# A macaron layer on eight cores: products of zeros ahead of TensorE's waits in six places

**Profiler page.** How to read it: one execution, slowest core, us unless ns; L and a number is a source line. 1 busy time by engine, 2 the same in 40 slices (tenths; PEclk the granted TensorE clock), 3 DMA queues, 4 the chain that set the end, 5 groups by cost and what they waited for, 6 DMA issues and landing times. The chain is left out here.

```text
span 2072.7 us, 88356 instructions; the slowest of 8 cores (2061.8 to 2072.7 us)
## 1 busy us (share of the span) xinstructions
PE 1969.4 (95%) x32727; PEld 1687.9 (81%) x32727; DVE 1771.3 (85%) x4304; ACT 1674.3 (81%) x3218; POOL 1735.5 (84%) x2196
## 2 busy tenths in 40 slices
PE   5999999999999999999999999999999789897887
PEld 3788888888888888888888888888886567776776
DVE  4999899998999999999999999999973679777884
ACT  3798888898889989889988988898984368776774
POOL 5899888998889989899889998899970489877873
PEclk8999999999999999999999999999998999999998
DMA  6111212112121121211212112211210021121110
GB/s 170 38 43 48 74 41 61 51 41 74 47 63 43 42 81 38 64 51 42 74 47 63 43 42 81 59 43 51 69 42 23 1 61 40 54 83 60 48 50 25
DMA packets 70220, 112.52 MB, mean 54 GB/s; under 512 B 10043, under 2 KB 39619, under 8 KB 68390
## 3 DMA queue, kind: packets, MB, share of 16 engines
q1 hardware_dynamic: 69798, 106.87, 18.1%
HBM read 46.93 MB, written 0.13 MB: 23 GB/s over the span
## 5 line engine op out<-in xcount | busy, mean ns | idle before, releaser
L1252 POOL TENSOR_TENSOR qk<-raw,scratch 128x512 f32<-128x512 f32 x468 | 599.6, 1282 | 55.1 <-PE bank L349 39.1
L1291 POOL TENSOR_TENSOR qk<-qk,inv 128x512 f32<-128x512 f32 x468 | 479.3, 1046 | 0.2 <-POOL inv L1279 0.2
L638 ACT ACTIVATE scratch<-bank 128x512 f32<-128x512 f32 x468 | 268.0, 595 | 164.5 <-PE bank L339 144.9
L337 PE MATMUL bank<-w_hi,x_hi 128*128 128x512 f32 x702 | 333.2, 475 | 18.9 <-issue 7.6
L938 DVE TENSOR_TENSOR scratch<-bank,tab 128x256 f32<-128x256 f32 x936 | 345.7, 411 | 3.6 <-POOL tab L1238 1.0
L947 DVE TENSOR_REDUCE sums<-scratch 128x8 f32<-128x512 f32 x468 | 317.3, 680 | 12.4 <-ACT scratch L638 8.9
L928 DVE TENSOR_TENSOR raw<-bank,tab 128x512 f32<-128x512 f32 x468 | 318.5, 683 | 0.4 <-ACT scratch L638 0.3
L1297 POOL TENSOR_TENSOR scratch<-scratch,rinv 128x512 f32<-128x512 f32 x234 | 243.1, 1043 | 74.2 <-DVE rinv L970 45.7
L627 ACT ACT_TABLE_LOAD x230 | 295.1, 1283 | 6.6 <-issue 2.5
L349 PE MATMUL bank<-identf,qk 128*128 128x128 f32 x1872 | 285.6, 278 | 14.1 <-POOL qk L1291 6.8
L696 ACT ACTIVATE pT<-bank 64x512 f32<-64x512 f32 x468 | 276.4, 591 | 9.2 <-PE bank L349 3.9
(11 more groups left out here) (157 smaller groups left out, 3676.6 us busy)
## 6 DMA issues: line engine op xcount, KB each, us to landing
v_area<-v_area SPq DMA_DIRECT2D x234, 192.0 KB, 3.2
wraw<-w_qkv_dram SPq DMA_DIRECT2D x11, 1536.0 KB, 8.0
v_area<-v_area SPq DMA_DIRECT2D x105, 128.0 KB, 2.3
trig_sb<-trig_dram SPq DMA_DIRECT2D x96, 128.0 KB, 3.1
wo<-w_o_dram SPq DMA_DIRECT2D x12, 512.0 KB, 4.6
w<-w_dram SPq DMA_DIRECT2D x12, 341.0 KB
w<-w_dram SPq DMA_DIRECT2D x12, 128.0 KB
xm<-x_t_dram SPq DMA_DIRECT2D x4, 256.0 KB, 7.5
```

Of the source, the lines that this page charges most:

```text
L337: nc.tensor.matmul(out[:, :], hi, w_part(w_hi, a.L, k), start=True, stop=False)
L1252: nc.gpsimd.tensor_tensor(qk[:, i, :], cosp[:, i, :], sinp[:, i, :], ALU.add).then_inc(rope_done[i], 1)
L1291: nc.gpsimd.tensor_tensor(heads(qk[:, i, :]), heads(qk[:, i, :]), per_head(rnorm[:, i, :]), ALU.mult).then_inc(norm_done[i], 1)
```

**Old kernel.**

| what | before |
|---|---|
| median of 3 runs | 2075.59 us |
| the profiled execution: its time, its span | 2074.47 us, 2072.7 us |
| spans of the eight cores | 2061.8 to 2072.7 us |
| PE, DVE, POOL, ACT busy (core 0) | 95%, 85%, 84%, 81% |
| granted clock, 20:25, 25:30, 30:35 us | 0.86, 0.50, 0.62 |
| granted clock, 40:50, 50:60, 60:80 us | 0.67, 0.84, 0.97 |
| granted clock, 100:150 us (PE busy 50.00 of 50) | 1.00 |
| granted clock, 1565:1570, 1570:1580, 1580:1585 us | 0.64, 0.50, 0.65 |
| granted clock, 1640:1645, 1645:1650, 1650:1655 us | 0.99, 0.50, 0.83 |
| granted clock, 2055:2060, 2060:2065, 2065:2073 us | 1.00, 0.63, 0.50 |

**Reference program.**

```python
x = x + 0.5 * ffn_ref(layernorm(x), ...)     # six layers
x = x + attn_ref(layernorm(x), Wqkv, Wproj)  # causal, 2048 x 2048
x = x + 0.5 * ffn_ref(layernorm(x), ...)     # the same six layers

# one layer of ffn_ref, 16 heads of 64, windows of 32 rows
x = attn_layer(shift_tokens(x), Wqkv, q_scale, k_scale, Wo) + x   # l2norm, rotary, softmax
x = ffn_layer(shift_tokens(x), ln_g, ln_b, W1, b1, W2, b2) + x    # layernorm, GELU gate
```

**Modification.** A tile of zeros in bf16 is set by VectorE as its first instruction. `keep_busy` multiplies it with itself, 512 columns wide, n times into a bank that the next product is about to overwrite. Where it is called, the wait for the bank is moved ahead of it, and the wait for the next product's data stays behind it. 11 such products also stand ahead of the wait for the first loads.

```diff
+        idle_tile = sb("idle_tile", [P, P], BF16)
+        def keep_busy(pe, bank, n):
+            for _ in range(n):
+                nc.tensor.matmul(bank[:, :].rearrange("p (j k) -> p j k", k=P), idle_tile[:, :],
+                                 idle_tile[:, :].unsqueeze(1).broadcast_to([P, BANK // P, P]), start=True, stop=True,
+                                 skip_group_check=True)
             def project(a, k, bank, *read):
                 pe.wait_ge(w_split, a.L * W_CHUNKS + k + 2)
+                out = take_bank(pe, bank, *read)
+                if a.n == 0 and k == 0:
+                    keep_busy(pe, out, 8)
+                elif a.n == LAST_N[0] + 1 and k == 1:
+                    keep_busy(pe, out, 20)
                 done(pe, x_lo_done, a)
-                out = take_bank(pe, bank, *read)
...
             def transpose_q(b, h):
+                bank = take_bank(pe, b.bank.q[h], (qt_done[h], b.n + 2))
+                if h == 0 and b.n < 2:
+                    keep_busy(pe, bank, 8 if b.n else 16)
                 done(pe, norm_done[h], b)
-                bank = take_bank(pe, b.bank.q[h], (qt_done[h], b.n + 2))
...
# in the same manner, the bank first, then keep_busy, then the wait for data:
# last tile (n == LAST_N[1]): mean 1, variance 2, spread 3, ffn_down 3
# first norm: norm_var_of(0) 5, norm_spread_of(0) 5, norm_var_of(1) 3
# passage: seam_means(2), (3) and (4) 2 each, seam_spreads(0) 2
         def norm_mean(pe, j):
+            bank = take_bank(pe, norm_bank(j, 0), (n_xc, j + 2))
+            if j == 1:
+                keep_busy(pe, bank, 8)
             if j > 0:
                 pe.wait_ge(ld_x, (CHUNKS - 1) * 16)
-            bank = take_bank(pe, norm_bank(j, 0), (n_xc, j + 2))
...
         @block.vector
         def _(dve):
             start_at_one(dve, DVE_SEMS)
+            nc.vector.memset(idle_tile[:, :], 0.0).then_inc(idle_ready, 1)
...
         @block.tensor
         def _(pe):
             start_at_one(pe, PE_SEMS)
+            pe.wait_ge(idle_ready, 1 + 1)
+            keep_busy(pe, banks[norm_bank(0, 0)], 11)
             pe.wait_ge(ld_const, CONST_LOADS * 16)
```

More of the change, by code:

```diff
@@ L167, in bass_macaron @@
         ld_first_w = [sem(f"ld_first_w{k}") for k in range(2)]
-        n_eps = sem("n_eps")
+        n_eps, idle_ready = sem("n_eps"), sem("idle_ready")
         ld_trig = [sem(f"ld_trig{i}") for i in range(TRIG_RING)]
@@ L426, in mean @@
             def mean(e):
+                bank = take_bank(pe, e.bank.mean, (xc_done, e.n + 2))
+                if e.n == LAST_N[1]:
+                    keep_busy(pe, bank, 1)
                 done(pe, y_done, e)
-                bank = take_bank(pe, e.bank.mean, (xc_done, e.n + 2))
                 nc.tensor.matmul(bank[:, 0:TILE], mean_w[:, :], tile_of(xB, e.t), start=True, stop=True)\
@@ L432, in variance @@
             def variance(e):
+                bank = take_bank(pe, e.bank.var, (eps_done, e.n + 2))
+                if e.n == LAST_N[1]:
+                    keep_busy(pe, bank, 2)
                 done(pe, fsq_done, e)
-                bank = take_bank(pe, e.bank.var, (eps_done, e.n + 2))
                 if e.first:
@@ L445, in spread @@
             def spread(f):
+                bank = take_bank(pe, f.bank.spread, (xn_done, f.n + 2))
+                if f.n == LAST_N[1]:
+                    keep_busy(pe, bank, 3)
                 done(pe, ln_root_done, f)
-                bank = take_bank(pe, f.bank.spread, (xn_done, f.n + 2))
                 nc.tensor.transpose(bank[:, 0:TILE], ln_inv[:, 0:1].broadcast_to([P, P]), identf[:, :])\
@@ L470, in ffn_down @@
             def ffn_down(f):
+                bank = take_bank(pe, f.bank.down, (x_done, f.n + 2))
+                if f.n == LAST_N[1]:
+                    keep_busy(pe, bank, 3)
                 done(pe, hid_done, f)
-                bank = take_bank(pe, f.bank.down, (x_done, f.n + 2))
                 for k, (off, n) in enumerate(HCH):
@@ L1515, in norm_var_of @@
         def norm_var_of(pe, j):
+            bank = take_bank(pe, norm_bank(j, 1), (n_eps, j + 2))
+            if j < 2:
+                keep_busy(pe, bank, 3 if j else 5)
             pe.wait_ge(n_sq, j + 2)
-            bank = take_bank(pe, norm_bank(j, 1), (n_eps, j + 2))
             for m in range(BANK // P):
@@ L1523, in norm_spread_of @@
         def norm_spread_of(pe, j):
+            bank = take_bank(pe, norm_bank(j, 2), (n_x, j + 2))
+            if j == 0:
+                keep_busy(pe, bank, 5)
             pe.wait_ge(n_root, j + 2)
-            bank = take_bank(pe, norm_bank(j, 2), (n_x, j + 2))
             for m in range(BANK // P):
@@ L1584, in seam_means @@
             a, b = SEAM[p]
+            bank = take_bank(pe, SEAM_MEAN_BANKS[p], (n_xc, CHUNKS + p + 2))
+            if p >= 2:
+                keep_busy(pe, bank, 2)
             pe.wait_ge(h_x, p + 2)
-            bank = take_bank(pe, SEAM_MEAN_BANKS[p], (n_xc, CHUNKS + p + 2))
             nc.tensor.matmul(bank[:, 0:(b - a) * P], mean_w[:, :], of_tiles(xm, a, b), start=True, stop=True)\
@@ L1608, in seam_spreads @@
             a, b = SEAM_X[j]
+            bank = take_bank(pe, SEAM_SPREAD_BANKS[j], (n_x, CHUNKS + j + 2))
+            if j == 0:
+                keep_busy(pe, bank, 2)
             if a < SEAM_LATE:
@@ L1612, in seam_spreads @@
                 pe.wait_ge(seam_step, ROOT_STEPS + 1)
-            bank = take_bank(pe, SEAM_SPREAD_BANKS[j], (n_x, CHUNKS + j + 2))
             for t in range(a, b):
@@ L2006, in bass_macaron @@
                    *max_done, *sub_done, *sum_done, *rinv_done, y_done, xc_done,
-                   eps_done, xn_done, hid_done, x_done, dve_zero, n_xc, n_eps, n_x, h_x, seam_step, row_xc, row_eps, row_x, c_max, c_neg, c_inv, c_pt_dve, c_on, c_x, c_gmax, c_sum]
+                   eps_done, xn_done, hid_done, x_done, dve_zero, idle_ready, n_xc, n_eps, n_x, h_x, seam_step, row_xc, row_eps, row_x, c_max, c_neg, c_inv, c_pt_dve, c_on, c_x, c_gmax, c_sum]
         POOL_SEMS = [x_lo_done, floor_done, newton_done, root_done, ln_root_done, tab_done, *rope_done, *norm_done, *pn_done, w_split, pool_init, n_root, row_root]
```

**Predicted.** From about 60 us on, TensorE bounds the first block at full clock, so only the edges move: start +0.5, passage +0.5, second block +4, last tile -2, sum +3 us, so 2078.6 us; range 2071 to 2084 us.

**After the run.** Run time stayed within half a per cent, up by 0.36%.

| | before | changed |
|---|---|---|
| median of 22 runs each, side by side | 2076.30 us | 2083.02 us |
| ratio to before, 95% interval | 1 | 1.0036 (1.0020 to 1.0053) |
| first product of the first norm, median of the eight cores | 6.2 us | 10.3 us |
| first projection | 16.5 us | 18.5 us |
| second norm chunk's mean product | 24.6 us | 28.9 us |

By the ratio the kernel is slower by 0.36% of 2076.3 us, 7.5 us. The landmarks are start times in one profiled execution of each kernel, each a median over the cores.

What follows compares the result with a forecast made beforehand.

Steps and rivals of the forecast that it cites:

- within 0.2%: Whole kernel: outcome class of a time within 0.2% of before, chance 0.48.
- slower by over 0.2%: Whole kernel: outcome class of a time over 0.2% slower than before, chance 0.38.
- The second block, forecast +4 us: Entry of the second block: 20 products behind a satisfied wait delay the last row's steps and the whole entry, +4 us.
- The start, forecast +0.5 us: First 60 us: slip of 3.9, return of 2.5, cost of 1.8 to 3.4, return of 3.5; about +0.5 us.
- The first product: Start: the 11 products begin near 5.3 us, last 4.7 us at half clock, and delay it by about 3.9 us.
- The chain up to the first projection: Start, behind the first product: its chain runs at full clock and returns some 2.5 us.
- The group ahead of the second norm chunk's mean product: Start, mean product at 24.47: it waited for its bank, so the 8 products add 1.8 to 3.4 us.
- 3.5 us of gain for that stretch: Start, up to 60 us: faster products return about 3.5 us.
- The passage, forecast +0.5 us: Passage: no idle time to fill; 8 products cost up to 3.4 us, may bring full clock back earlier; +0.5 us.
- The strongest rival: Clock full through passage and from first tile: some 7 us and 3 more, 2069 us; faster by over 0.2% had 0.14.
- The last tile, forecast -2 us: Last tile: twelve feed-forward products, 2.93 us before, take about half at full clock; with the down products, -2 us.

**Why the prediction held in its time and direction, and where its terms were off.**

The forecast was 2078.6 us, 3 us slower than before, in a range of 2071 to 2084 us. Measured are 2083.02 us and a ratio of 1.0036 (1.0020 to 1.0053), 7.5 us slower. So the direction and the range held, the time by 1 us, while the loss is two and a half times the forecast one; "within 0.2%" had the higher chance, 0.48, and it came out as "slower by over 0.2%", which had 0.38. The main cause is that 36 of the products of zeros stand where the next real product had nothing left to wait for: the 20 ahead of the second block, and two groups of 8 at the start. With those 36 taken out and all others kept, the kernel took 2076.16 us, 0.9993 (0.9982 to 1.0004) of before.

**The second block, forecast +4 us: right, it was +4.3 us.** The forecast was that the 20 products stand behind a satisfied wait and push the last row of the causal attention, for which GpSimd waits with its second-block work behind it. From the last weighting product to the transpose of the last row's root it took 5.34 us before and 9.65 us after, on every core, and GpSimd's wait for the variance grew from 3.29 to 7.63 us. With the 20 alone taken out, the stretch is 5.34 us again; added alone to the kernel before, they cost 3.5 us by the ratio (1.0017, 1.0007 to 1.0027) and 4.3 us in the stretch. GpSimd takes the root and its rotary work in a fixed program order, and its next multiplication, at 1646.47 us, starts only behind the root at 1645.95 us.

**The start, forecast +0.5 us: mis-sized, it was +6.1 us in the profiled execution and +3.4 us in another with the same code there.** The first product slipped by 4.2 us, from 6.15 to 10.34 us on the median core, where 3.9 us were forecast; the 11 products began at 6.00 us instead of near 5.3 us, but took 4.0 to 4.9 us instead of 4.7 us. The chain up to the first projection gave 2.2 us of that back, where 2.5 us were forecast. The group ahead of the second norm chunk's mean product was named as standing behind a bank wait, at 1.8 to 3.4 us; without it and its twin that product stands at 25.5 us, with it at 28.9 us.

What was missing is the twin, the 8 ahead of the second tile's transposes. The forecast had no term for it and booked 3.5 us of gain for that stretch. The trace of before had the answer (core 0, rows of three engines from one timeline):

```profile
54.71 3.03 POOL L1291 TENSOR_TENSOR qk<-qk,inv 128x512 f32<-128x512 f32 x3
...
56.16 1.28 DVE L959 TENSOR_TENSOR scratch<-bank,mx 128x512 f32<-128x512 f32 x2
...
57.58 1.19 PE L349 MATMUL bank<-identf,qk 128*128 128x128 f32 x5 [2.85 <-DVE scratch L959]
```

The idle time of 2.85 us ahead of the transposes was ended by VectorE's subtraction in the softmax, which reads the bank up to 57.44 us. It was not ended by the data, the normalised queries: they are the first of the three multiplications that GpSimd began at 54.71 us, of about 1 us each. With the bank's wait moved ahead of the eight, they took 1.9 us at full clock or 3.2 to 3.6 us where they ran mostly at half. The two groups together moved the first mean product by 5.9 us (82.0 us with them, 76.1 us without), or by 3.2 us in the execution with the faster start (79.3 us with them).

The forecast gain was too large as well. Without the two groups the slip fell from 2.0 us at the first projection to 0.2 us at the first mean product, a gain of 1.8 us and not 3.5 us. With the two groups put ahead of the bank wait and the 20 left out, it was 3.1 us: the first mean product stands at 74.8 us, against 75.9 us before.

**The passage, forecast +0.5 us: read from a core that is not typical.** The forecast took core 0, where the clock fell to 0.50 and no idle time was left. On six of the eight cores the passage before the change took 18.3 us; only cores 0 and 1, with 21.8 and 20.7 us, were slow. In the 15 us ahead of the fall the largest idle time was 0.68 us on core 0, and the same 0.68 us stands on core 7, where the clock stayed at 1.00; what decides between the two is not shown. The strongest rival priced the full clock here at some 7 us; from the first `seam_means` product to the transpose of the last row's root it took 86.4 us on core 0 and 81.5 to 82.1 us on the six, so there were at most 4.9 us to win. The 8 products do not hold the clock: in the changed kernel's profiled execution four of the eight cores still took 20.2 to 21.3 us, which lifts the median from 18.3 to 19.4 us, and in the five other kernels that have these products it was one core or two. Where the clock stays full, the passage takes 18.5 us with them. But the kernel before with only the 20 products ahead of the second block added, which has none in the passage, takes 18.5 to 18.7 us on five cores, so a cost of the 8 products is not shown.

**The last tile, forecast -2 us: right in kind, 1.6 us in size.** The twelve feed-forward products take 1.60 instead of 2.93 us. From the last mean product to the end it is 11.3 us on the median core, and 12.9 us before. The first two groups, 1 and 2 products, leave 0.47 and 0.29 us of idle time behind them. The other two, 3 products each, start when VectorE and ScalarE have read a bank, at 2067.63 and 2071.04 us on core 7, and end about when the data come, the root at 2068.33 us and the hidden tile at 2071.94 us; so they cost next to nothing, but leave no room for more. By the Trainium skill, page "TensorE: Matmul & The Clock Gate", section "HAM oscillation — how this bites in real kernels", a kernel whose TensorE waits for loads between its batches of matmuls falls to half rate in each wait and starts each next batch cold. The last tile shows such a fall with short waits: the idle times there were 0.69, 0.72, 1.00 and 0.44 us before the twelve products ran at half clock.

**The sum.** By the profiled execution 6.1 + 1.1 + 4.3 - 1.6 = 9.9 us; with the start's other value of 3.4 us and a passage at full clock, 3.4 + 0.2 + 4.3 - 1.6 = 6.3 us. The 7.5 us of the runs lie between. The times do not split the loss between the 20 and the two groups: by the ratios the 20 taken out alone gave back 7.9 us and the two groups alone 6.2 us, but all 36 together only 8.9 us, and without the 20 the two groups cost 1.0 us. Each of these has an interval of about 2 us to either side or more, and the start varies from launch to launch; only the stretches above show what each one costs.

The strongest rival, a time of 2069 us if the clock stayed full, did not come. TensorE stood idle for 3.96 us ahead of the second norm chunk's bank and for 6.49 us behind the last row's root, no product of zeros stood in either, and what followed ran at half clock on core 7; and the passage was slow on four cores all the same.

**What to carry to other kernels.**

Filling a wait with useless work is free only if the filler is issued ahead of the wait that really ends last. Read what released the real product before placing it: if that was the bank's reader, the filler must stand ahead of the bank wait and write elsewhere; with the 20 gone, the kernel took 0.9998 of the time before with the two groups of 8 behind the bank wait, 0.9993 without them, and 0.9983 (0.9971 to 0.9994) with them ahead of it. And check that the gap stands at that instruction at all, on more than one core, because a gap further down in program order is not reached: the 6.4 us gap that the 20 products might have filled stood behind four projections and the last row's four steps, and was still 6.5 us long. Where the filler ends just as the data come, as twice in the last tile, one product more would have to push the real one.

**What the runs showed of the hardware.**

The length of one group of products of zeros varied by a factor of two with the clock: in one execution of the kernel without the 20, the 8 at 25.75 us took 3.57 us and the 8 at 59.53 us took 1.90 us. In the changed kernel's trace they start 0.427 us apart at half clock (within the 8 at 25.49 us, from the second on) and 0.216 us apart at full clock (within the 20 at 1637.01 us). The Trainium skill, page "TensorE: Matmul & The Clock Gate", section "Wait — 56ns, not 53.3ns?", gives 426.7 and 215.7 ns for 512 columns cold and warm; the trace agrees.

TensorE began each profiled launch at half clock, though the profile lists 1.00 for the first 20 us (core 0 before, core 7 changed): in the kernel before, two projections at 17.10 and 17.53 us started 0.43 us apart, and in the changed kernel the first products of zeros, from 6.00 us on, 0.43 us. The granted clock of the first microseconds has to be read from the spacing.

On two cores of one execution the same idle times ended differently: in the kernel before, core 0 fell to a granted clock of 0.64 from 1565 to 1570 us and 0.50 behind it, and core 7 stayed at 1.00, both with idle times of 0.44 and 0.68 us ahead of it.
